# Starting a mixture of experts before its routing has ended: 71 expert blocks in two parts of 25 and 46, with 28 result places and no barrier

## The chip, the cores and the metric

One Trainium2 chip, one NeuronCore of it (core 0). The metric is the device time of one execution in microseconds; the time of the kernel before is the median of three runs. Engines are named as in the profile: PE (TensorE), PEld (its weight loads), DVE (VectorE), ACT (ScalarE), POOL (GpSimd), SP (SyncE, which here only issues DMAs).

## The reference

x is (128, 64, 128) float32, so 8192 tokens of width 128. Four layers, each a gated cross attention on a context of the same shape and a gated feed-forward. The change touches the fourth layer's feed-forward and what runs around it:

```python
x = x + tanh(g_xattn[3]) * L3_xattn(layernorm(x), ctx, ctx)     # 16 heads, per sequence of 64
xn = layernorm(x)
probs = softmax(xn @ router_w.T)                # 8 experts
p, i = top_k(probs, 2); p = p / (p.sum() + 1e-8)
out = sum over the two chosen experts e of  p_e * (new_gelu(xn @ w1[e].T + b1[e]) @ w2[e].T + b2[e])
x = x + tanh(g_ffn[3]) * out                    # hidden width 512
```

The first layer's feed-forward is a mixture of experts too (SwiGLU, plus a shared expert); the second and third are dense.

## The kernel before

x stays in SBUF (x_sb: 64 tiles of 128 tokens). Attention goes through CHUNKS = 16 chunks u of four tiles, each with four steps s; all engines run hand-written in-order programs that meet at semaphores. In attention_routed(3) the routing of the finished tokens is woven into the same turns: chunk c = u - 3 is transposed and gets its logits (turn_x, route, logits_out), and for each group g of eight tiles DVE picks the two experts in 32 small dependent steps, each with a wait for the one before (shifted, probabilities, first_choice, second_choice, counts, gates, places; all have line L2062 in the profile), PE computes ranks (rank), and POOL scatters the normalised rows into the experts' regions of the DRAM buffer xg (scatter, two indirect DMAs for each k; 64 values of k, eight to a group). Routing lags, so the turns run to u = 20: u = 16 to 20 have no attention in them.

Before the change this is followed by block_table(3) on DVE (L2268): 18 small dependent steps that turn the counts of tokens per expert into a table of NB = 71 blocks (of 256 rows of one expert each), by which rows and weights are fetched. Then all five engines meet at barrier 6. POOL reaches it only after its last scatter, as it scatters in attention_routed and not behind the barrier as in the first layer. Then experts(3):

- SP fetches the 256 rows of block j into xin (ring of RBUF = 3, 132 KB, L490). It waits until block j - 3 was transposed and its four "rows" steps are done.
- ACT fetches the expert's weights (ring of WBUF = 4, 578 KB, L1224), evicts the transposed rows (L1215) and does four Gelus a block (L1248).
- PE: for each j: turn_x(j+1) (L1695), up(j) (L1717, eight matmul records), down(j-1) (L1730, sixteen).
- DVE: result(j-1) adds the bias (L2339) and multiplies with the gate (L2342) into ysb, then rows(j+1), four steps on 128x2 (L2322 to L2327) that compute the target rows yidx and gates ygate. rows(j) waits until the results of block j - 3 have landed in DRAM, as yidx, ygate and ysb are rings of three.
- POOL scatters each block's results to the DRAM buffer yg with two indirect DMAs (L781).

When all have landed, SP reads yg back (L508), POOL and DVE add it to x, and ACT writes the output, sixteen pieces in turn.

The functions named inverse, normalise, out_proj and x_update finish a chunk's attention: its weighted values go to DRAM (L922) and back (vsum, heads_in, L389), ACT takes the reciprocal by Ln and Exp (L934, L936), DVE multiplies (aT, L1884), PE projects (L1410), DVE adds to x (L1890).

## Time and profile before

| | us |
|---|---|
| median of 3 runs | 2740.33 (2736.38 to 2758.74) |
| the profiled execution | 2747.52 |
| its span | 2745.6 |
| mean granted clock of PE | 0.922 of 2.4 GHz |
| busy in the span: PE, DVE, ACT, POOL | 2288.2, 1563.9, 1410.4, 961.8 |

The span is the profiled execution from its first to its last instruction; 1.9 us of its time lie outside. The last third of a millisecond, from the end of the fourth attention on, is the part that the change touches, and all rows below but four are from it.

### The profile page before, as it was taken

What the parts mean: (1) busy time and instruction counts of PE and PEld (TensorE: products, weight loads), DVE (VectorE), ACT (ScalarE), POOL (GpSimd) and SP (SyncE); (2) the same over time, 40 slices, a digit from 0 to 9 for tenths busy, and PEclk for the clock granted to TensorE, in tenths of its full rate; (3) what the DMA queues carried; (4) which work ended last, traced back from release to release, by engine and by line L of the source; (5) the groups of instructions that cost most, each with busy time, mean ns of one, the idle gap of its engine ahead of it and who ended that gap; (6) DMA issues with size and microseconds to landing.
All of it is one profiled execution on the core that took longest, in us unless ns stands there. A gap on an engine that the chain in (4) does not pass through costs nothing. (4 is left out here: it accounts for less than half of the span.)

```text
span 2745.6 us, 65883 instructions
## 1 busy us (share of the span) xinstructions
PE 2288.2 (83%) x23798; PEld 1662.2 (61%) x23798; DVE 1563.9 (57%) x4193; ACT 1410.4 (51%) x2147; POOL 961.8 (35%) x1041
## 2 busy tenths in 40 slices
PE   5888783899996999789999998999688887179993
PEld 3555552599984555567777774555455554078993
DVE  5788886544444888622222225899778887323333
ACT  3666562333333777644454455777567665034441
POOL 4447676444443222100000000122212456734455
PEclk8999885899998999989999999999799998589997
DMA  3322222266663444456000001333222332156777
GB/s 101 103 83 79 79 73 81 77 195 204 211 198 98 121 115 118 125 237 295 3 0 0 0 0 53 101 106 102 68 67 84 95 94 97 50 184 205 223 223 242
DMA packets 180687, 315.05 MB, mean 115 GB/s; under 512 B 27985, under 2 KB 102745, under 8 KB 179482
## 3 DMA queue, kind: packets, MB, share of 16 engines
q1 hardware_dynamic: 116658, 152.24, 19.0%
q10 hardware_dynamic: 46528, 123.96, 13.5%
q0 software_dynamic: 17280, 35.95, 3.8%
q8 instruction: 134, 2.20, 0.3%
q14 instruction: 87, 0.71, 0.1%
HBM read 221.60 MB, written 112.59 MB: 122 GB/s over the span
## 5 line engine op out<-in xcount | busy, mean ns | idle before, releaser
L1876 DVE TENSOR_REDUCE mx<-psS 128x16 f32<-128x1024 f32 x256 | 312.5, 1221 | 203.5 <-PE psS L1361 195.4
L781 POOL DMA_INDIRECT yg<-ysb,yidx x284 | 275.5, 970 | 342.9 <-DVE ysb L2336 150.9
L1372 PEld LDWEIGHTS psT<-ident,work 128*128 128x128 f32 x2048 | 238.5, 147 | 169.9 <-ACT work L901 85.4
L1361 PE MATMUL psS<-kexp,qT 64*64 64x512 f32 x2048 | 290.4, 637 | 50.6 <-DVE work L1878 36.9
L909 ACT ACTIVATE work<-psT 128x1024 f32<-128x1024 f32 x256 | 261.0, 1020 | 134.0 <-PE psT L1372 131.1
L1878 DVE TENSOR_TENSOR work<-psS,mx 128x1024 f32<-128x1024 f32 x256 | 313.4, 1224 | 8.8
L901 ACT ACTIVATE work<-work 128x1024 f32<-128x1024 f32 x256 | 269.6, 1053 | 87.9 <-DVE work L1878 72.6
L1372 PE MATMUL psT<-ident,work 128*128 128x128 f32 x2048 | 288.0, 286 | 31.5 <-ACT work L901 16.9
L568 POOL TENSOR_TENSOR ve<-mv,eps 128x4 f32<-128x4 f32 x81 | 16.2, 200 | 816.6 <-DVE mv L1810 816.0
L1730 PEld LDWEIGHTS psY<-w_ffn,work 128*128 128x128 f32 x1988 | 244.7, 192 | 13.1 <-issue 4.3
L1730 PE MATMUL psY<-w_ffn,work 128*128 128x128 f32 x1988 | 246.4, 276 | 3.7 <-DVE ysb L2336 1.8
L706 POOL DMA_INDIRECT xg<-gio,posi x192 | 191.7, 998 | 107.0 <-issue 55.6
L1388 PE MATMUL psO<-work,v 128*32 128x64 f32 x8192 | 179.4, 229 | 13.4 <-issue 8.9
L1388 PEld LDWEIGHTS psO<-work,v 128*32 128x32 f32 x8192 | 134.4, 114 | 60.6 <-issue 57.7
L1763 PEld LDWEIGHTS psO<-w_ffn,work 128*128 128x128 f32 x1024 | 131.6, 192 | 59.6 <-issue 49.7
L1763 PEld LDWEIGHTS psY<-w_ffn,work 128*128 128x128 f32 x1024 | 131.9, 192 | 53.5 <-issue 53.5
L1821 DVE TENSOR_SCALAR xn<-x_sb,mv,rstd 128x128 f32<-128x128 f32 (+1 forms) x324 | 122.6, 441 | 41.7 <-POOL rstd L570 41.7
L1162 ACT ACTIVATE work<-psT,b 128x512 f32<-128x512 f32 x128 | 88.0, 687 | 103.7 <-PE psT L1753 103.5
L2322 DVE TENSOR_TENSOR yflag<-xin,eb 128x2 f32<-128x2 f32 x142 | 23.1, 163 | 202.7 <-DMA yg<-ysb,yidx 169.0
L1162 ACT ACTIVATE work<-psS,b 128x512 f32<-128x512 f32 x128 | 87.0, 686 | 100.4 <-PE psS L1753 100.3
L1753 PE MATMUL psS<-xT,w_ffn 128*128 128x512 f32 x256 | 131.6, 606 | 5.7 <-SPq L256 5.7
L1763 PE MATMUL psO<-w_ffn,work 128*128 128x128 f32 x1024 | 133.3, 276 | 2.9 <-ACT work L1162 2.9
(259 smaller groups left out, 4283.4 us busy)
## 6 DMA issues: line engine op xcount, KB each, us to landing
w_ffn<-in_wmoe ACTq DMA_DIRECT2D x71, 578.0 KB
w_ffn<-in_wmoe ACTq DMA_DIRECT2D x71, 576.0 KB
xg<-in_pads SPq DMA_DIRECT2D x8, 4356.0 KB
rawd<-raw ACTq DMA_DIRECT2D x64, 512.0 KB
vsum<-rawd SPq DMA_DIRECT2D x128, 256.0 KB
xin<-xg SPq DMA_DIRECT2D x142, 132.0 KB
ctxT<-in_ctxT SPq DMA_DIRECT2D x64, 256.0 KB
kexp<-kT SPq DMA_DIRECT2D x1016, 16.0 KB
```

The lines of the kernel that those rows point to most:

```text
L706: e.indirect_dma_start(out=xg[lay], out_offset=bass.IndirectOffsetOnAxis(ap=posi[:, g, c, t:t + 1], axis=0), in_=ring[g % 4][:, t, :], in_ ...
L781: e.indirect_dma_start(out=yg, out_offset=bass.IndirectOffsetOnAxis(ap=yidx[:, b, t:t + 1], axis=0), in_=ysb[:, b, t, :], in_offset=None, ...
L901: e.activation(sc[:, s % 2], sc[:, s % 2], ACT.Exp).then_inc(p_ok, 1)
L909: e.activation(pT[:, s % 2, :], psT[:, :], ACT.Copy).then_inc(pt_ok, 1)
L1162: e.activation(hbuf[:, n % 4, :], psU[n % 4], ACT.Gelu, bias=b1[:, hb:hb + 1]).then_inc(f["act_ok"], 1)
L1361: m = e.matmul(psS[64 * half:64 * half + 64, 512 * k:512 * k + 512], qT[64 * k:64 * k + 64, b, c:c + SEQ], kexp[64 * k:64 * k + 64, b, :, ...
L1372: m = e.transpose(psT[:, r * P:(r + 1) * P], sc[:, s % 2, 2 * r:2 * r + 2, :].rearrange("p a b -> p (a b)"), ident[:, :])
L1388: m = e.matmul(psO[32 * c:32 * c + 32, to:to + 64], v2[:, b, 2 * s + half, 64 * c + 32 * hi:64 * c + 32 * hi + 32], pT[:, s % 2, at:at + 6 ...
L1730: mm = e.matmul(psY[:, t * D:(t + 1) * D], mh[:, b, k * SLOT + t * P:k * SLOT + (t + 1) * P], w[:, d0 + k * D:d0 + (k + 1) * D], start=(k ...
L1763: m = e.matmul(y[:, t * D:(t + 1) * D], hbuf[:, n % 4, t * P:(t + 1) * P], w_ffn[:, 2048 + hb * D:2048 + (hb + 1) * D], start=(hb == 0 and ...
L1876: e.tensor_reduce(mx[:, :], src, AX, ALU.max).then_inc(s_max, 1)
L1878: e.tensor_tensor(sc[:, s % 2], src, over_keys(mx[:, :]), ALU.subtract).then_inc(s_sub, 1)
```

## The change

The fourth layer's experts are cut in two. From the counts after four of eight groups (4096 tokens) a first table of NA = 25 blocks is made, all of them full blocks of rows that are already scattered (first_table, 18 steps on DVE in the four steps of turn 15; rank adds one matmul and ACT one copy for the counts). PE, ACT and DVE then work on blocks 0 to 9 in turns 16 to 20, two in a turn, at s = 1 and s = 3, between the routing of the last groups. SP fetches the rows of the first three blocks ahead of the last chunk's vsum. Block_table(3) and barrier 6 are gone; the second table, for 46 blocks, is made by second_table in nine pieces of two steps, one ahead of each of blocks 10 to 18. The rows of block 25 wait for all scatters. POOL scatters the rest of the rows first, from k = 40 on held back by the number of blocks transposed (the last, k = 63, by that of 21), and only then the results, block by block; so results are kept in 28 places (yidx3, and ysb3 in the key and value buffers of attention), and rows(j) waits for the results of block j - 28 instead of j - 3. The transposed rows of an expert block go to psQ instead of psX, as psX is in use by routing.

```diff
+NA = 4 * GT * P * 2 // SLOT - (E - 1)
+TAIL = 10
+RES3 = 28
...
+        yidx3 = sb("yidx3", [P, RES3, 2], I32)
+        ysb3 = [kexp[:, k // 8, k // 2 % 4, 256 * (k % 2):256 * (k % 2) + 256].rearrange("p (t d) -> p t d", t=2) if k < 16
+                else v2[:, (k - 16) // 8, (k - 16) % 8, :].rearrange("p (t d) -> p t d", t=2) for k in range(RES3)]
...
+                if lay == 3:
+                    experts(3, 0, RBUF)
                 heads_in(None, CHUNKS - 1)
                 sp.wait_ge(kexp_in, 16 * H * CHUNKS * (lay + 1))
...
-            def experts(lay):
+            def experts(lay, lo, hi):
                 m = MO[lay]
-                if lay == 0:
-                    sp.wait_ge(pad_done, 16 * E)
-                else:
-                    sp.wait_ge(m["tab"], 1)
-                for k in range(4):
-                    sp.wait_ge(m[f"sd{k}"], 16 * 2 * GT * (NG // 4))
+                def dispatched(n):
+                    for k in range(4):
+                        sp.wait_ge(m[f"sd{k}"], 16 * 2 * GT * n)
                 def rows_in(j):
                     b = j % RBUF
+                    if lay == 3 and j in (0, NA):
+                        sp.wait_ge(m["tabA" if j == 0 else "tab"], 1)
+                    row = sp.value_load(table[0:1, j, 0:1], min_val=0, max_val=XROWS - SLOT)
                     if j >= RBUF:
                         sp.wait_ge(m["t_ps"], j - RBUF + 1)
                         sp.wait_ge(m["row"], 4 * (j - RBUF + 1))
-                    row = sp.value_load(table[0:1, j, 0:1], min_val=0, max_val=XROWS - SLOT)
-                    sp.dma_start(xin[:, b, :, :], xg[lay][bass.ds(row, SLOT), :].rearrange("(t p) d -> p t d", p=P))                        .then_inc(xl[b], 16)
-                for j in range(NB):
+                    if lay == 3 and j in (0, NA):
+                        dispatched(1 if j == 0 else 2)
+                    sp.dma_start(xin[:, b, :, :], xg[lay][bass.ds(row, SLOT), :].rearrange("(t p) d -> p t d", p=P))\
+                        .then_inc(xl[b], 16)
+                if lay == 0:
+                    sp.wait_ge(pad_done, 16 * E)
+                    dispatched(2)
+                for j in range(lo, hi):
                     rows_in(j)
+                if hi < NB:
+                    return
...
+                if lay == 3:
+                    done = 8 * (NG - 3)
+                    for k in range(first, done):
+                        scatter(k)
+                    for k in range(done, 8 * NG):
+                        if k == done + 2:
+                            norm(CHUNKS - 1)
+                        e.wait_ge(m["t_ps"], 1 + (k - done) * 7 // 8)
+                        scatter(k)
+                    for j in range(NB):
+                        result_out(3, j)
+                    return
...
-            def results_out(lay):
-                m = MO[lay]
-                for j in range(NB):
-                    e.wait_ge(m["y_ok"], j + 1)
-                    b = j % RBUF
-                    for t in range(2):
-                        e.indirect_dma_start(out=yg, out_offset=bass.IndirectOffsetOnAxis(ap=yidx[:, b, t:t + 1], axis=0),
-                                             in_=ysb[:, b, t, :], in_offset=None, bounds_check=YROWS - 1)\
-                            .then_inc(ys[b], 16)
+            def result_out(lay, j):
+                e.wait_ge(MO[lay]["y_ok"], j + 1)
+                b = j % RBUF
+                if lay == 3 and j >= RBUF:
+                    e.wait_ge(ys[b], 2 * row_count(3, j - RBUF))
+                place = yidx[:, b, :] if lay == 0 else yidx3[:, j % RES3, :]
+                value = ysb[:, b, :, :] if lay == 0 else ysb3[j % RES3]
+                for t in range(2):
+                    e.indirect_dma_start(out=yg, out_offset=bass.IndirectOffsetOnAxis(ap=place[:, t:t + 1], axis=0),
+                                         in_=value[:, t, :], in_offset=None, bounds_check=YROWS - 1)\
+                        .then_inc(ys[b], 16)
+            def results_done(lay):
                 for b in range(RBUF):
                     e.wait_ge(ys[b], 32 * (1 + lay // 3) * len(range(b, NB, RBUF)))
...
+                    if lay == 3 and g == 4:
+                        e.activation(tcnt[:, :], psX[:, 2 * GT * E:2 * GT * E + E], ACT.Copy)
...
+                        if lay == 3 and s % 2 == 1 and not inside:
+                            j = 2 * (u - CHUNKS) + s // 2
+                            experts(3, j, j + 1)
...
-                        e.activation(xgT[:, j % 2, :], psX[:, 0:SLOT], ACT.Copy).then_inc(m["t_sb"], 1)
+                        e.activation(xgT[:, j % 2, :], psQ[:, 0:SLOT], ACT.Copy).then_inc(m["t_sb"], 1)
...
+                    if lay == 3 and j in (0, NA):
+                        e.wait_ge(m["tabA" if j == 0 else "tab"], 1)
...
-            barrier(e, 6)
-            experts(3)
+            experts(3, TAIL, NB)
...
+                    if lay == 3 and g == 4:
+                        e.matmul(psX[:, 2 * GT * E:2 * GT * E + E], ones16[:, :], macc[:, 1, 0, :], start=True, stop=True)
...
+                        if lay == 3 and u == CHUNKS - 1:
+                            first_table(s)
+                        if lay == 3 and s % 2 == 1 and not inside:
+                            j = 2 * (u - CHUNKS) + s // 2
+                            experts(3, j, j + 1)
...
+            def first_table(part):
+                m = MO[3]
+                k = [[0, 4, 8, 12][part]]
+                def step(fn, *args):
+                    if k[0] > 0:
+                        e.wait_ge(m["ta"], k[0])
+                    fn(*args).then_inc(m["ta"], 1)
+                    k[0] += 1
+                kk = tcon[:, 0:32].rearrange("p (a b) -> p a b", a=1).broadcast_to([P, E, 32])
+                low = tcon[:, 32 + NB:].rearrange("p (a b) -> p a b", a=E)
+                cmp32 = w_ffn[:, 0:32 * E].rearrange("p (a b) -> p a b", a=E)
+                sq = w_ffn[:, 32 * E:32 * E + E * E].rearrange("p (a b) -> p a b", a=E)
+                ge = w_ffn[:, 512:512 + NA * E].rearrange("p (a b) -> p a b", a=NA)
+                gn = w_ffn[0:1, 1024:1024 + NA * E].rearrange("p (a b) -> p a b", a=NA)
+                if part == 0:
+                    e.wait_ge(m["rk"], 5)
+                    step(e.tensor_scalar, ta[:, 0, 0:E], tcnt[:, :], float(1 - SLOT), None, ALU.add)
+                    step(e.tensor_tensor, cmp32, ta[:, 0, 0:E].rearrange("p (a b) -> p a b", b=1).broadcast_to([P, E, 32]),
+                         kk, ALU.is_gt)
+                    step(e.tensor_reduce, ta[:, 1, 0:E], cmp32, AX, ALU.add)
+                    step(e.tensor_tensor, sq, ta[:, 1:2, 0:E].broadcast_to([P, E, E]), low, ALU.mult)
+                if part == 1:
+                    step(e.tensor_reduce, ta[:, 4, 0:E], sq, AX, ALU.add)
+                    step(e.tensor_scalar, ta[:, 2, 1:E + 1], ta[:, 4, 0:E], float(NA), None, ALU.min)
+                    step(e.tensor_tensor, ta[:, 3, 0:E], ta[:, 2, 1:E + 1], ta[:, 2, 0:E], ALU.subtract)
+                    step(e.tensor_tensor, ge, ta[:, 2:3, 1:E + 1].broadcast_to([P, NA, E]),
+                         tcon[:, 32:32 + NA].rearrange("p (a b) -> p a b", b=1).broadcast_to([P, NA, E]), ALU.is_le)
+                if part == 2:
+                    step(e.tensor_tensor, gn, ge[0:1], ta[0:1, 3:4, 0:E].broadcast_to([1, NA, E]), ALU.mult)
+                    step(e.tensor_reduce, eb[:, 0, 0:NA], ge, AX, ALU.add)
+                    step(e.tensor_scalar, eb[:, 1, 0:NA], eb[:, 0, 0:NA], -1.0, float(E), ALU.mult, ALU.add)
+                    step(e.tensor_reduce, tj[:, 1, 0:NA], gn, AX, ALU.add)
+                if part == 3:
+                    step(e.tensor_tensor, tj[:, 2, 0:NA], tcon[0:1, 32:32 + NA], tj[:, 1, 0:NA], ALU.subtract)
+                    step(e.tensor_scalar, tj[:, 3, 0:NA], eb[0:1, 0, 0:NA], float(REGION), None, ALU.mult)
+                    step(e.scalar_tensor_tensor, tj[:, 4, 0:NA], tj[:, 2, 0:NA], float(SLOT), tj[:, 3, 0:NA], ALU.mult, ALU.add)
+                    step(e.tensor_copy, table[:, 0:NA, 0], tj[:, 4, 0:NA])
+                    step(e.tensor_scalar, tj[:, 0, 0:NA], eb[0:1, 0, 0:NA], float(P), None, ALU.mult)
+                    step(e.tensor_copy, table[:, 0:NA, 1], tj[:, 0, 0:NA])
+                    e.wait_ge(m["ta"], k[0])
+                    e.drain().then_inc(m["tabA"], 1)
+            def second_table(part):
+                m = MO[3]
+                k = [2 * part]
+                NR = NB - NA
+                def step(fn, *args):
+                    e.wait_ge(m["cnt_ps"], 1 + k[0])
+                    fn(*args).then_inc(m["cnt_ps"], 1)
+                    k[0] += 1
+                kk = tcon[:, 0:32].rearrange("p (a b) -> p a b", a=1).broadcast_to([P, E, 32])
+                low = tcon[:, 32 + NB:].rearrange("p (a b) -> p a b", a=E)
+                cmp32 = work[:, 2048:2048 + 32 * E].rearrange("p (a b) -> p a b", a=E)
+                sq = work[:, 2560:2560 + E * E].rearrange("p (a b) -> p a b", a=E)
+                ge = work[:, 3072:3072 + NR * E].rearrange("p (a b) -> p a b", a=NR)
+                gn = work[0:1, 3584:3584 + NR * E].rearrange("p (a b) -> p a b", a=NR)
+                if part == 0:
+                    step(e.tensor_copy, tn[:, 0, :], psO[:, 0:E])
+                    step(e.tensor_tensor, cmp32, tn[:, 0, :].rearrange("p (a b) -> p a b", b=1).broadcast_to([P, E, 32]),
+                         kk, ALU.is_gt)
...
+                if part == 8:
+                    step(e.tensor_scalar, tj[:, 0, NA:], eb[0:1, 0, NA:], float(E - 1), float(P), ALU.min, ALU.mult)
+                    step(e.tensor_copy, table[:, NA:, 1], tj[:, 0, NA:])
+                    e.wait_ge(m["cnt_ps"], 1 + k[0])
+                    e.drain().then_inc(m["tab"], 1)
...
-                        e.wait_ge(ys[b], 2 * row_count(lay, j - RBUF))
+                    ring_ = RBUF if lay == 0 else RES3
+                    place = yidx[:, b, :] if lay == 0 else yidx3[:, j % RES3, :]
+                    if j >= ring_:
+                        e.wait_ge(ys[(j - ring_) % RBUF], 2 * row_count(lay, j - ring_))
                     e.tensor_tensor(flag, xin[:, b, :, D], eb[:, 1, j:j + 1].broadcast_to([P, 2]), ALU.is_equal).then_inc(m["row"], 1)
                     e.wait_ge(m["row"], 4 * j + 1)
-                    e.tensor_tensor(yidx[:, b, :], xin[:, b, :, D + 1], flag, ALU.subtract).then_inc(m["row"], 1)
...
+                        value = ysb3[j % RES3]
+                        e.tensor_tensor(value, y, wg[:, wb, 1028:1156].rearrange(
                             "p (a d) -> p a d", a=1).broadcast_to([P, 2, D]), ALU.add).then_inc(m["b_ok"], 1)
                         e.wait_ge(m["b_ok"], j + 1)
-                        e.tensor_tensor(ysb[:, b, :, :], ysb[:, b, :, :], gate_, ALU.mult).then_inc(m["y_ok"], 1)
-                rows(0)
-                for j in range(NB):
+                        e.tensor_tensor(value, value, gate_, ALU.mult).then_inc(m["y_ok"], 1)
...
-            block_table(3)
-            barrier(e, 6)
-            experts(3)
+            for part in range(9):
+                second_table(part)
+                experts(3, TAIL + part, TAIL + part + 1)
+            experts(3, TAIL + 9, NB)
```

## Rows read from the trace of the kernel before

**Rows 1.** Busy us of each engine by stretch; then PEclk, DMA share, GB/s

```profile
2320.00:2356.00 36.00, 12.14 (x72) 10.27 (x71) 20.25 (x92) 4.87 (x13) 24.53 (x27) 0.50 0.21 72
2356.00:2412.00 56.00, 0.34 (x2) 0.29 (x3) 8.59 (x32) 0.22 (x1) 35.82 (x37) 0.50 0.20 63
2412.00:2702.00 290.00, 274.17 (x1846) 254.31 (x1845) 98.92 (x425) 133.11 (x356) 135.81 (x140) 0.97 0.67 208
2705.00:2746.00 41.00, 0.00 (x0) 0.00 (x0) 13.01 (x16) 0.00 (x0) 21.19 (x16) 0.50 0.95 308
```

**Rows 2.** The chain that ended last, 2320 to 2412: start, us, what

```profile
2325.20 5.40 DMA vsum<-rawd
...
2387.50 19.29 POOLq L256
```

**Rows 3.** Timeline of turns 15 to 20: start, us, engine line op

```profile
2307.85 1.09 PE L1361 MATMUL psS<-kexp,qT 64*64 64x512 f32 x8 [2.52 <-DVE work L1878]
...
2324.63 0.60 ACT L1075 ACTIVATE v<-psX 128x512 f32<-128x512 f32 x1 [2.92 <-issue]
...
2337.22 0.74 DVE L1890 SCALAR_TENSOR_TENSOR x_sb<-psX,tg,x_sb 128x512 f32<-128x512 f32 x1
...
2358.23 0.19 PE L1627 MATMUL psO<-macc,ones 128*128 128x8 bf16 x1 [2.27 <-issue]
```

**Rows 4.** First and last step of the block table: first layer's, then fourth's

```profile
464.43 0.16 DVE L2268 COPY tn<-psO 128x8 f32<-128x8 f32 x1
...
471.25 0.15 DVE L2268 TENSOR_TENSOR padrow<-tn,rbc 1x8 int32<-1x8 f32 x1
...
2367.31 0.15 DVE L2268 COPY tn<-psO 128x8 f32<-128x8 f32 x1
...
2391.66 0.15 DVE L2268 TENSOR_TENSOR padrow<-tn,rbc 1x8 int32<-1x8 f32 x1 [1.20 <-DVE table L2268]
```

**Rows 5.** Timeline of the experts' start, DMA issues of ACT and SP among it

```profile
2407.50 3.60 ACTq L1224 DMA_DIRECT2D w_ffn<-in_wmoe  x4
...
2409.11 2.02 SPq L490 DMA_DIRECT2D xin<-xg  x3
...
2417.31 3.62 PE L1717 MATMUL psS<-xgT,w_ffn 128*128 128x256 f32 x8
...
2427.02 1.95 PE L1730 MATMUL psY<-w_ffn,work 128*128 128x128 f32 x16
```

**Rows 6.** The chain that ended last, in steady blocks: start, us, what

```profile
2498.16 1.73 PE psT L1717 x8
...
2528.02 1.73 PE psT L1717 x8
```

**Rows 7.** Who waited for whom in the experts: us in total, times, longest

```profile
DVE yflag L2322 <- DMA yg<-ysb,yidx: 104.6, 61, 4.7
...
PE psX L1695 <- DMA xin<-xg: 7.8, 6, 3.4
```

**Rows 8.** Timeline of the experts' end

```profile
2698.38 2.02 PE L1730 MATMUL psY<-w_ffn,work 128*128 128x128 f32 x16 [0.61 <-issue]
...
2705.69 29.05 SPq L508 DMA_DIRECT2D work<-yg  x16
```

**Rows 9.** Timeline of POOL: first and last of 32 row scatters

```profile
2362.09 0.97 POOL L706 DMA_INDIRECT xg<-w_ffn,posi  x1 [0.30 <-issue]
...
2401.82 0.97 POOL L706 DMA_INDIRECT xg<-gio,posi  x1 [0.30 <-issue]
```

**Rows 10.** POOL's result scatters: all (ns min/median/max), and one behind a wait

```profile
L781 POOL DMA_INDIRECT yg<-ysb,yidx x142: 966/970/979, 2427.0 to 2703.4; - x142
...
2445.62 0.97 POOL L781 DMA_INDIRECT yg<-ysb,yidx  x1 [0.71 <-issue]
```

**Rows 11.** Timeline of ACT in the second feed-forward: a change of tables

```profile
1317.80 1.28 ACT L1150 ACT_TABLE_LOAD   x1
1319.09 0.23 ACT L1150 ACTIVATE rt<-rt 128x32 f32<-128x32 f32 x1
```

98 lines of the change are left out of this document (66 added, 32 removed).

## The prediction

> **What bounds the kernel now.** I read the busy time by stretch first, then the chain that ended last, then the timeline of the stretches that the change touches. The kernel runs through phases; only the last three matter here. From 2320 to 2412 the last routing, the block table and the barrier leave PE almost idle: 12.1 us busy in the first 36 us and 0.3 us in the next 56, at the lower of its two clock levels (granted 0.50, so 1.2 GHz) [rows 1]. The chain shows what ends this stretch: POOL's scatters of rows (the last begins at 2401.82 [rows 9]) and the wait at its drain and barrier, 19.29 us in the chain [rows 2]. DVE's block table ends some 10 us earlier, at 2391.8 [rows 4]. From 2412 to 2702 the experts run: PE is busy 274 of 290 us, with the clock granted at 0.97, DVE 99, ACT 133, POOL 136 [rows 1]; PE bounds them. In steady blocks the up matmuls of block j and of block j + 8 start at 2498.16 and 2528.02, which makes 29.86 / 8 = 3.73 us a block [rows 6]. From 2705 on the results are read and written with the DMA engines busy at 0.95 [rows 1]; nothing in the change touches that, and I take its 40 us as they are.
>
> **The sum is made for one number:** when SP begins to read the results back, 2705.69 before [rows 8]. What it moves, the whole moves.
>
> **The tail, turns 16 to 20.** The first table's 18 steps lie in turn 15. At the first layer's rate of (471.25 - 464.43) / 17 = 0.40 us a step [rows 4], 12 steps that come before the last part of the turn cost 4.8 us; most are shorter than the wide ones of that table and DVE has some idle time there, but PE waits there for DVE (2.52 us [rows 3]), so they are on the path: I take 2 us, between 0 and 5. Next the last chunk's weighted values. Before, they are back in SBUF at 2325.20 + 5.40 = 2330.6 [rows 2], and ACT's inverse begins. Now two things stand ahead. SP issues three fetches of rows, 2.02 us [rows 5], ahead of the load of vsum. And ACT, which is in order, has block 0 ahead of inverse: from its copy at 2324.63 [rows 3], plus the 2 us, it needs 0.6 for that copy, 3.60 for the four weight issues, then up(0) on a slow PE 3.62 [rows 5], a table load 1.28 [rows 11], 2.3 for transposes and Gelus (an estimate: ACT's 133.1 us over 71 blocks are 1.9 a block [rows 1], and 0.4 for PE's transposes), and a load back, 1.28: 2339.3. That is 8.7 us later than 2330.6, and it hides SP's 2 us. Then x_update(15), at 2337.22 before [rows 3], stands behind DVE's result(0), and that behind transpose, up(1) and down(0) on PE: 3.62 and about 3.6 at the low clock and 1 us more, of which some 1.5 us lie beside DVE's own routing steps: 6.7 us. So x_update(15) comes at about 2337.2 + 15.4 = 2352.6.
>
> From there eight blocks (2 to 9) share four turns with the routing of two groups. PE needs 8 x 3.73 = 29.9 us for the blocks and about 6 us for its routing matmuls (half of the 12.1 us in the first row [rows 1]). Both Exps of the softmax now stand between Gelus, so four more table loads of 1.28 us [rows 11], half of them hidden behind PE: 2.6 us. For hand-overs between engines in lock step I add 3 us. That gives 2352.6 + 41.5 = 2394 for the end of slot 9. Bounds: if all PE idle time of 2320 to 2356 (23.9 us [rows 1]) took up block work, the old end of PE's routing, 2358.4 [rows 3], plus 37.3 less 23.9 gives 2372. If the eight blocks all ran at the low clock, at 3.62 against 1.9 us for each half (the down half at the high level is 1.95 [rows 5]), 8 x 3.44 = 28 us more, 2422. The first stretch [rows 1] is bound by a chain through DVE and ACT, the engines that the blocks use too, which is nearer to a sum than to full overlap; so I stay at 2394.
>
> On the table loads the trace shows 1.28 us, the next activation starting 0.01 us behind and no idle time ahead [rows 11]. The Trainium skill, ScalarE: Activation LUTs, What ACT_TABLE_LOAD costs, adds a drain of about 1.38 us to each switch to another set; six extra switches would make it 8 us more, 2675 instead of 2667, if all lay on the path. The trace doesn't show that drain, and no term here uses it.
>
> **Blocks 10 to 70.** 61 x 3.73 = 227.5 us. The wait of rows(j) for the results of block j - 3 (104.6 us of DVE's waiting [rows 7]) is gone; it cost PE only by way of SP, whose fetch stands behind rows(j - 3): PE waited 7.8 us for rows [rows 7], 10 us with small waits behind DVE. With the ring of 28, half of it goes, as the transfers themselves stay: I leave 5 us, between 0 and 10. DMA traffic rises with the pace, from 208 GB/s at 290 / 71 = 4.08 us a block to 227 at 3.73, share 0.73 for 0.67; the last stretch moves 308 at 0.95 [rows 1], so there is room. Second_table puts 18 steps into nine blocks, 0.8 us each at 0.40 a step; DVE is busy 99 of 290 us [rows 1], and that idle time hides them; without it they would cost 7 us. PE ends at 2394 + 227.5 + 5 = 2626.5.
>
> **POOL.** Its scatters of rows are held back to the last blocks: k = 63 waits for the transpose of block 20, nine slots on, 2394 + 33.6 = 2427.6, and ends 2.6 us later, 2430.2. Only then come 142 result scatters. At (2401.82 - 2362.09) / 31 = 1.28 us each [rows 9] they take 182 us, to 2612. PE's end is 14 us later, so POOL catches up just before the end, and the last results trail PE as before, 2705.69 - 2700.40 = 5.3 us [rows 8]. DVE's new wait, rows(28) for the results of block 0, passes: block 0 is scattered at 2433 and landed some 5 us on, slot 27 comes at 2457, and POOL is the faster from there. Queued behind that wait would be result(j) and so PE. SP's wait for all scatters at block 25 passes too: they have landed at about 2435, and the block is due on PE at 2394 + 14 x 3.73 = 2446, less a fetch of some 7 us. It is close, but at most 2 us are at stake.
>
> **Sum.** 2626.5 + 5.3 = 2632, against 2705.7: 74 us less. The profiled execution, 2747.5, becomes 2674; it stood 7.2 us above the median, so the median becomes 2740.3 - 73.7 = 2667.
>
> **Rivals.**
> 1. POOL sets the end (chance 0.15). One scatter behind a semaphore shows a gap of 0.71 us in place of 0.30 [rows 10]. If each pair pays it, a pair is 0.97 + 0.71 + 0.97 + 0.30 = 2.95 us, 71 of them 209 us, the end 2642 with 2 us of landing: 2677. If in addition the landing of block j - 3 is late (the new wait on ys), up to 2690. Against it: 32 scatters in a row keep 1.28 us across two group waits. All 142 took 966 to 979 ns with DVE a third busy [rows 10]. The Trainium skill, SBUF — State Buffer, Who interferes with whom, says that DVE in a two-port mode blocks GpSimd fully, which would stretch scatters under DVE's work; in these rows it doesn't show, and the times above do without it.
> 2. The tail is dearer (0.22): slow clock and lock step on four engines, to the bound of 2422 and 28 us more: 2695. The granted 0.50 from 2320 to 2356 speaks for it [rows 1]; that PE would be busy over two thirds of the time speaks against. Here belongs too that the change doesn't do what it says, the ten blocks only waiting for the routing: 2358.4 + 10 x 3.73 and a start of 13 us, 2409, so 2682.
> 3. The tail is cheaper (0.11): 2372 gives 2645.
> 4. Slower than before (0.05): the dependent steps run at the rate of the fourth layer's table, (2391.66 - 2367.31) / 17 = 1.43 us a step against 0.40 for the same code in the first layer [rows 4]. I can't say what makes the difference; before it cost nothing, as POOL was later. Now the steps of routing in the tail (76) and both tables (36) stand between blocks: 112 x 1.03 = 115 us, 2782. It is slower than before from 72 slow steps on, by over 1% from 98.
>
> **How the numbers follow.** Forecast 2667, own range 2655 to 2680, chance 0.47. With rivals 1 to 3 the range is 2640 to 2705; rival 4 and the ends of the others are left out, under 0.2. A change within 1% is about what can't be told from none for this kernel: that ends at 2713. Faster by more 0.91, within 0.05, slower 0.04.
>
> **What would show it.** Slot 9's down matmuls near 2394 on the timeline, and x_update(15) near 2353; table loads in turns 16, 17 and 19; blocks at 3.73 us and PE's wait for rows under 8 us; POOL without idle time from 2430 until just before the end; SP's read back at 2632. If POOL is still busy 10 us after PE's last matmul, rival 1 holds; if DVE's steps are 1.4 us apart, rival 4. Wrong altogether would be a long stall at block 25 or 28, or weights that PE waits for.

## The result and the profile after

Timed beside each other on the same chips, the changed kernel takes 2730.43 us (median of 15 runs, 2722.55 to 2740.48) and the kernel before 2745.02 us (15 runs). The ratio is 0.9943, 95% interval 0.9925 to 0.9960: 0.6% faster, where the forecast was 2667 us with a range of 2640 to 2705. The profiled execution took 2722.86 us, its span 2720.9.

By stretches the profile after reads (busy us of PE, PEld, DVE, ACT, POOL, each with its instructions; then PEclk, DMA share, GB/s):

```profile
2356.00:2412.00 56.00, 48.99 (x340) 44.93 (x338) 26.53 (x121) 25.00 (x64) 29.52 (x31) 0.97 0.57 183
2412.00:2500.00 88.00, 42.17 (x254) 37.89 (x254) 15.21 (x69) 18.85 (x50) 54.66 (x57) 0.73 0.39 123
2500.00:2600.00 100.00, 99.92 (x695) 94.16 (x694) 35.31 (x162) 49.30 (x134) 51.50 (x55) 1.00 0.71 229
2600.00:2680.00 80.00, 74.46 (x516) 68.94 (x514) 26.63 (x118) 35.26 (x96) 41.70 (x43) 1.00 0.63 197
2680.00:2721.00 41.00, 0.00 (x0) 0.00 (x0) 13.00 (x16) 0.00 (x0) 21.22 (x16) 0.50 0.96 309
```

The change does what it says: from 2356 to 2412, where PE had worked 0.34 us [rows 1], it now works 49 us. From 2500 on blocks run at the steady pace, and the last stretch is as before. The second row is the odd one. In its 88 us PE is busy 42, DVE and ACT are idler than in any other row that has blocks in it, the DMA engines are at 0.39, and only POOL is busy. The timeline of DVE, PE, ACT and POOL there (start us, us, engine line op, in brackets the idle time before it and who ended it):

```profile
2431.06 0.42 DVE L2491 TENSOR_TENSOR v<-psY,w_ffn 128x256 f32<-128x256 f32 x1 [2.21 <-PE psY L1778]
...
2470.58 0.42 DVE L2491 TENSOR_TENSOR v<-psY,w_ffn 128x256 f32<-128x256 f32 x1 [38.11 <-remote]
...
2487.68 0.42 DVE L2491 TENSOR_TENSOR v<-psY,w_ffn 128x256 f32<-128x256 f32 x1 [15.68 <-remote]
...
2431.92 1.95 PE L1778 MATMUL psY<-w_ffn,work 128*128 128x128 f32 x16
2433.70 0.38 PE L1743 MATMUL psQ<-ident,xin 128*128 128x128 f32 x2
2433.92 1.89 PE L1765 MATMUL psT<-xgT,w_ffn 128*128 128x256 f32 x8
2471.16 3.75 PE L1778 MATMUL psY<-w_ffn,work 128*128 128x128 f32 x16 [35.34 <-issue]
...
2477.58 0.38 ACT L1255 ACTIVATE xgT<-psQ 128x256 f32<-128x256 f32 x1 [38.47 <-issue]
...
2430.74 0.97 POOL L812 DMA_INDIRECT yg<-kexp,yidx  x1 [0.30 <-issue]
...
2480.48 0.97 POOL L812 DMA_INDIRECT yg<-v,yidx  x1 [0.30 <-issue]
2489.36 0.97 POOL L812 DMA_INDIRECT yg<-v,yidx  x1 [7.91 <-DVE v L2494]
```

DVE's result(19) waits 38 us for the down matmuls of block 19 (L1778), which by PE's own row had run from 2431.92 to 2433.87. ACT waits 38 us for a transpose (L1743) that ran at 2433.70. PE waits for DVE's result. Nobody is missing data; everybody is missing word from PE. POOL meanwhile issues 40 scatters of kept results, one each 1.275 us, from 2430.74 to 2481.45; some six microseconds after it first stands still, all engines run again.

The trace also records when each semaphore was updated. The counters that PE raises at the end of an up half (two for each block) and of a down group, in us:

```
up half:  2427.50 2428.37 | 2435.38 2438.25 | 2486.05 2487.50 | 2487.76 2487.82
down:     2427.36 2431.04 | 2470.56 2487.66 | 2492.21 2496.08 2499.87
```

All 71 updates of the down groups are on record and 123 of the 142 of the up halves, so I match the latter by the Gelus that wait for them, which start up to 0.1 us behind. Up(19) starts at 2426.46 and its two updates stand at 2427.50 and 2428.37, 1.0 and 1.9 us behind. Up(20) starts at 2430.19; 2435.38 and 2438.25 are 5.2 and 8.1 us behind. Up(21) starts at 2433.92; 2486.05 and 2487.50 are 52 and 54 us behind. The down group of block 19 ended at 2433.87; its update is recorded at 2470.56, and DVE starts 0.02 us later. The next ones trickle in at 2486 and 2487.5, and once POOL has stood still, three come within 0.2 us. So PE's semaphore updates are delivered late, in their order, while POOL issues scatters without a pause. Word of the DMAs is not late: result 3's two scatters end at 2439.35 and 2440.62 and the updates of their landing stand from 2440.44 and 2441.71 on, 1.1 us behind.

The end keeps its shape, as in [rows 8] (last down matmuls on PE; SP's first read-back):

```profile
2673.79 2.02 PE L1778 MATMUL psY<-w_ffn,work 128*128 128x128 f32 x16 [1.20 <-issue]
...
2681.09 28.99 SPq L526 DMA_DIRECT2D work<-yg  x16
```

**A common origin.** Executions differ by some 20 us in the phases ahead of the change. I therefore count from x_update(13), the last point that the change doesn't touch: DVE's row at 2307.62 before and here

```profile
2299.78 0.74 DVE L1939 SCALAR_TENSOR_TENSOR x_sb<-psX,tg,x_sb 128x512 f32<-128x512 f32 x1
```

From it to the read-back it was 2705.69 - 2307.62 = 398.1 us before, is 2681.09 - 2299.78 = 381.3 us now, and should have been 398.1 - 73.7 = 324.4 us. Of the 24.7 us between the two spans 7.8 come from ahead of that point and 16.8 from the stretch that is changed. The prediction is 57 us short.

### The profile page after: what moved, and what is told of

Same layout as the page of the kernel before. It is cut to its first block and busy times, and to the rows that moved or that the text cites. A ratio compares the mean times of both kernels' runs of the same rounds, so it can differ in the third digit from the quotient of the medians.

```text
span 2720.9 us, 65950 instructions
## 1 busy us (share of the span) xinstructions
PE 2288.5 (84%) x23799; PEld 1661.5 (61%) x23799; DVE 1560.0 (57%) x4211; ACT 1419.5 (52%) x2155; POOL 962.1 (35%) x1042
## 5 line engine op out<-in xcount | busy, mean ns | idle before, releaser
L1778 PE MATMUL psY<-w_ffn,work 128*128 128x128 f32 x1988 | 251.0, 279 | 46.6 <-issue 37.7
L1778 PEld LDWEIGHTS psY<-w_ffn,work 128*128 128x128 f32 x1988 | 247.7, 195 | 59.2 <-issue 45.3
L812 POOL DMA_INDIRECT yg<-ysb,yidx x142 | 137.8, 970 | 177.3 <-DVE ysb L2487 152.0
L1813 PE MATMUL psY<-w_ffn,work 128*128 128x128 f32 x1024 | 132.4, 275 | 0.0
```

The source lines that it names most:

```text
L812: e.indirect_dma_start(out=yg, out_offset=bass.IndirectOffsetOnAxis(ap=place[:, t:t + 1], axis=0), in_=value[:, t, :], in_offset=None, bou ...
L1778: mm = e.matmul(psY[:, t * D:(t + 1) * D], mh[:, b, k * SLOT + t * P:k * SLOT + (t + 1) * P], w[:, d0 + k * D:d0 + (k + 1) * D], start=(k ...
L1813: m = e.matmul(y[:, t * D:(t + 1) * D], hbuf[:, n % 4, t * P:(t + 1) * P], w_ffn[:, 2048 + hb * D:2048 + (hb + 1) * D], start=(hb == 0 and ...
```

## The experiments

All but the fourth are the changed kernel with the edit shown. "The burst" is POOL's run of result scatters at the start, and a "software DMA" one that POOL issues, as all scatters are. "From the origin" is the time from x_update(13) to the read-back.

### Pauses in the burst, and the burst moved

`e1_paced`, in POOL's last loop:

```
     for j in range(NB):
+        e.wait_ge(m["t_ps"], 22 + j * 46 // 70)
         result_out(3, j)
```

> The changed kernel with one wait more: ahead of result j, POOL waits until TensorE has turned 22 + j*46/70 blocks, so that the 20 results kept by then go out two scatters at a time with pauses between, spread over all blocks, and not in one run of 40. Theory: in the changed kernel's trace TensorE, VectorE and ScalarE stop from 2436 to 2488 us although nothing that they wait for is open, and this goes with POOL issuing 40 scatters (and the last row scatters before them) without a pause, 1.275 us each; with pauses the stop of some 50 us is gone, the time falls from 2730 to 2675 to 2690 us, and results are read back 45 to 55 us earlier. Rival A (the place of the results in the key and value buffers, or the block at which they start, makes the stop): the stop stays, 2725 to 2735 us. Rival B (POOL's total work decides): 2730 us or more, as POOL ends later.

2707.6 us (4 runs), ratio 0.9885 (0.9862 to 0.9909); 370.2 us from the origin. The full stop is gone and PE works 77.2 of the 88 us where it had worked 42.2:

```profile
2412.00:2500.00 88.00, 77.22 (x499) 69.87 (x497) 25.87 (x118) 35.85 (x95) 53.25 (x55) 0.96 0.67 203
2500.00:2600.00 100.00, 80.62 (x533) 73.44 (x534) 28.29 (x126) 39.86 (x106) 59.34 (x62) 0.97 0.61 188
```

But in the second row PE is busy 80.6 where it had been 99.9, so only part was won. 46/70 was my slip: it asks POOL for 70/46 x 2.55 = 3.88 us of work a block of 3.73 us, and POOL goes on in runs of six scatters with pauses of 2.1 us. Rival A is out.

`e2_moved` holds the whole burst back:

```
+    e.wait_ge(m["t_ps"], 27)
     for j in range(NB):
         result_out(3, j)
```

> The changed kernel, but POOL holds every result back until TensorE has turned 27 blocks, and then scatters the kept ones without a pause. Theory: blocks 20 to 26 run at 3.73 us each, without the stop at 2436 us; the stop begins some 5 to 10 us after the later start of the scatters (near 2455 us), and is longer, as 26 results wait: 26 * 2.55 = 66 us of unbroken issuing, a stop of 55 to 62 us, time 2730 to 2745 us. Rival A (something at block 20 itself, whatever POOL does): the stop stays at block 20, near 2436 us. Rival C (it was chance in one trace): no stop, time near 2680 us.

2736.83 us (10 runs), ratio 0.9987 (0.9967 to 1.0006). The burst begins at 2456.44, and the chain of what ended last shows two stops from 2461 on:

```profile
2457.36 2.60 PE psY L1779 x16
2459.99 0.43 DVE v L2492
...
2461.31 33.85 another core or an unknown queue
...
2496.54 33.09 another core or an unknown queue
```

The blocks from 20 on, where the changed kernel had stopped, ran on until 2460; the stop came 5 us behind the burst's start and grew with it to 67 us. It belongs to the burst, not to a block or a buffer.

`e3_breaks`: ahead of results 4, 8, ..., 24,

```
+        if j % 4 == 0 and 0 < j < 28:
+            e.wait_ge(ys[(j - 1) % RBUF], 2 * row_count(3, j - 1))
```

> The changed kernel, where ahead of results 4, 8, 12, ..., 24 POOL also waits until the scatters of the result before have landed, a pause of one or two us after every 8 scatters (10 us). It tells the length of the unbroken run from the share of the time that POOL issues. Theory (it is the unbroken run; what the other engines lack gets through in each pause): the stop is cut into pieces of at most 5 us each, time 2680 to 2705 us. Rival D (it is POOL's share of the time, still 85 to 90 per cent): the stop stays nearly whole, 2720 to 2730 us.

2716.69 us (4 runs), ratio 0.9926 (0.9898 to 0.9954); 373.1 us from the origin. The chain:

```profile
2431.78 9.39 another core or an unknown queue
...
2446.94 6.00 another core or an unknown queue
...
2458.22 6.64 another core or an unknown queue
...
2505.08 16.88 another core or an unknown queue
```

Each pause of some 2 us lets about two blocks through; then PE's word is missing again for 6 to 9 us, and for 17 us after the last break: seven pieces with 58.9 us in all, where I had given at most 5 us to each. The stop is cut up, not removed. The time lies between the two theories, nearer to D, POOL's share.

### The same thing in the kernel before

`e4_quiet` is the kernel before, where the last 28 row scatters wait for the block table:

```
+    if lay == 3 and c == 0:
+        e.wait_ge(m["tab"], 1)
     scatter(k)
```

> The kernel before, but the last 28 row scatters (14 of POOL's steps of two) wait until the block table is made. Theory (unbroken issuing by POOL also slowed the kernel before): the 18 steps of the block table take about 0.40 us each as in layer 0, so 7 us in place of 24.4 us, and ScalarE's and TensorE's work around it has no gaps of its own; the experts begin when the 28 late scatters are out, 36 us after the table, so the whole takes 2745 to 2755 us. Rival E (the steps are slow for a reason of their own, the sizes or the place of their operands): the steps stay at 1.43 us each.

2744.11 us (one run; I had given 2745 to 2755). DVE's table on the timeline, with POOL still issuing until 2359.4 and idle from there:

```profile
2357.36 0.42 DVE L2270 TENSOR_REDUCE tn<-work 128x8 f32<-128x256 f32 x1 [0.27 <-DVE work L2270]
2358.75 0.23 DVE L2270 TENSOR_TENSOR work<-tn,tcon 128x64 f32<-128x64 f32 x1 [0.97 <-DVE tn L2270]
2360.15 0.22 DVE L2270 TENSOR_REDUCE tn<-work 128x8 f32<-128x64 f32 x1 [1.17 <-DVE work L2270]
2360.40 0.75 DVE L2270 TENSOR_TENSOR work<-tn,tcon 128x568 f32<-128x568 f32 x1
...
2365.36 0.15 DVE L2270 TENSOR_TENSOR padrow<-tn,rbc 1x8 int32<-1x8 f32 x1
```

While POOL issues, the steps of the table, each of which waits for DVE's own semaphore, start 0.7 to 2.0 us apart, the last two of these waits 1.40 us each; from 2360.4 on each follows within 0.04 us of its forerunner's end, and 13 steps take 5.1 us. The whole table takes 10.9 us, not the 7 expected, as its first five steps fell beside scatters; with POOL issuing throughout it had taken 24.4 us [rows 4]. Rival E is out: the slow steps of [rows 4] were the first sign of the same delay, and it reaches DVE's updates too.

### Issuing, or what is issued

`e13_few` lets the first 20 results' scatters write 16 rows in place of 128, so the rest of these rows isn't written:

```
-    ...IndirectOffsetOnAxis(ap=place[:, t:t + 1], ...), in_=value[:, t, :], ...
+    n = 16 if lay == 3 and j < 20 else P
+    ...IndirectOffsetOnAxis(ap=place[0:n, t:t + 1], ...), in_=value[0:n, t, :], ...
```

> The changed kernel, where the scatters of results 0 to 19 (the 40 that were kept) write 16 rows each in place of 128, so the rest of these rows isn't written; their count and place in POOL's order stay. It tells POOL's issuing as such from the rows that a scatter hands to the DMA engines. If each scatter still keeps POOL for some 1.27 us and the mere issuing delays TensorE's semaphore updates, the stop from 2434 us on stays, 2720 to 2735 us. If it is the rows (128 addresses read and 128 transfers each), the stop is gone or under 10 us: 2675 to 2695 us; POOL may then also need less than 1.27 us a scatter, and its backlog of 20 results is gone sooner than in 51 us.

2726.41 us (9 runs), ratio 0.9937 (0.9916 to 0.9958). A scatter still takes POOL 0.85 us (timeline), and the chain holds one stop of 50 us:

```profile
2433.32 0.85 POOL L813 DMA_INDIRECT yg<-kexp,yidx  x1 [0.30 <-issue]
```

```profile
2429.81 49.84 another core or an unknown queue
2479.68 0.44 DVE v L2492
```

An eighth of the rows changes nothing, so the rows that a scatter hands to the DMA engines are not the cause. What is left is the issuing by POOL, or what every scatter brings whatever its rows, such as the 16 counts by which its landing raises a semaphore; no run tells these two apart.

This trace holds a second thing, which goes against a simple reading. The stop outlasts the unbroken issuing:

```profile
2461.12 0.85 POOL L813 DMA_INDIRECT yg<-kexp,yidx  x1 [0.30 <-issue]
...
2467.09 0.85 POOL L813 DMA_INDIRECT yg<-v,yidx  x1 [1.96 <-issue]
...
2471.28 0.85 POOL L813 DMA_INDIRECT yg<-v,yidx  x1 [1.94 <-issue]
```

From 2462.9 to 2477.7 POOL issues four pairs, 4.2 us from one to the next, with gaps of 1.9 us between them; from 2462.5 to 2479.5 it is busy 6.82 of 17 us, a share of 0.40. Why it slows down the trace doesn't show. PE's word, due at 2431, still comes only at 2479.7, 2 us behind the last of these scatters. Behind a long burst such gaps let nothing through here, while the breaks of e3_breaks, of the same length, did.

### How much of a gap it takes

`e6_fill` makes POOL do work of its own between pairs of scatters:

```
     result_out(3, j)
+    if j > 0:
+        e.wait_ge(m["idle"], j)
+    e.memset(idle[:, :], 0.0).then_inc(m["idle"], 1)      # 128x512
```

> The changed kernel, where POOL fills a tile of 128x512 that nobody reads after every two scatters (0.52 us in the trace of before), so the scatters go in twos with a gap of about 0.8 us in place of 0.3 us, and POOL never waits for another engine there. It tells a gap in the issuing of software DMAs from a wait. Theory (a gap is enough for the other engines' updates): no stop of 38 us; blocks of 3.7 to 4.5 us while the backlog lasts, POOL's results take 71 * 3.1 = 220 us from 2430 us, time 2695 to 2715 us. Rival (POOL must stand still at a wait; its own work keeps the others out as its DMAs do): the stop of TensorE stays and grows with the burst, 2730 us or more.

`e9_ones` has a fill of 128x256 behind every single scatter, `e15_wide` two fills of 128x512 behind every pair.

> The version in which POOL fills an unread tile after every two scatters, changed to a fill of half the size (128x256) after every single scatter. The issuing of software DMAs is then broken up into single ones; POOL's work stays within 5 per cent of that version's. If the length of an unbroken run of scatters is what delays TensorE's semaphore updates, blocks come near 3.73 us while the backlog lasts and the time is 2685 to 2700 us; if the share of POOL's time in scatters is what counts, the blocks stay at some 4.2 us and the time is that version's, 2700 to 2712 us.

> The changed kernel with two fills of 128x512 (1.08 us) after every two scatters, so a gap of 1.25 us and 0.3 us in 3.5 us: POOL issues 56 per cent of the time, as against 66 per cent with one fill, 71 per cent with a fill of half the size, and 76 per cent without. If TensorE's updates get through by POOL's share of time in issuing, blocks are at 3.73 to 3.85 us while the backlog lasts, TensorE ends at 2625 to 2640 us, and POOL's results, 71 * 3.5 = 249 us from 2430 us, end at 2679 us and set the time, 2722 to 2732 us. If blocks stay at 4.2 us the share is not what decides.

`e12_late_fill` has 128x256 behind every pair, and the later weights of the next section.

> The changed kernel with a fill of 128x256 (0.33 us) after every two scatters and the weights of blocks 1 to 3 behind the Gelu of block 0: the better half of what was measured so far, with a smaller gap. POOL needs 71 * 2.8 = 199 us from 2430 us, and TensorE's blocks take 4.2 to 4.6 us while the backlog lasts; what one wins the other loses, so 2700 to 2712 us, 1.0 to 1.4 per cent below the kernel before. Under 2695 us would say that POOL's work sets the time alone.

POOL's rows in e6_fill and e12_late_fill:

```profile
2465.35 0.98 POOL L816 DMA_INDIRECT yg<-kexp,yidx  x1 [0.17 <-issue]
2466.63 0.97 POOL L816 DMA_INDIRECT yg<-kexp,yidx  x1 [0.30 <-issue]
2467.61 0.54 POOL L778 MEMSET idle<- 128x512 f32 x1
2468.31 0.98 POOL L816 DMA_INDIRECT yg<-kexp,yidx  x1 [0.17 <-issue]
```

```profile
2466.32 0.98 POOL L816 DMA_INDIRECT yg<-kexp,yidx  x1 [0.17 <-issue]
2467.60 0.97 POOL L816 DMA_INDIRECT yg<-kexp,yidx  x1 [0.30 <-issue]
2468.57 0.34 POOL L778 MEMSET idle<- 128x256 f32 x1
2469.07 0.98 POOL L816 DMA_INDIRECT yg<-kexp,yidx  x1 [0.16 <-issue]
```

A pair takes 2.96 us in the first, 2.75 us in the second. The table sets POOL's share of time in scatters beside what PE got done, its down matmuls (16 a block, so 171 at 3.73 us a block). Both are taken over the 40 us that begin 10 us behind POOL's first result scatter, as that one starts anywhere from 2427 to 2456 us.

| kernel | scatters | share | down matmuls | from the origin, us | ratio |
|---|---|---|---|---|---|
| changed kernel | unbroken, 2.55 us a pair | 0.76 | 16 | 381.3 | 0.9943 |
| e2_moved | unbroken, 2.55 us a pair | 0.76 | 16 | 394.6 | 0.9987 |
| e12_late_fill | pairs, 2.75 us | 0.71 | 32 | 377.1 | 0.9918 |
| e9_ones | single, 2.94 us for two | 0.67 | 96 | 370.2 | 0.9904 |
| e6_fill | pairs, 2.96 us | 0.66 | 112 | 365.9 | 0.9889 |
| e16_best (below) | pairs, 3.1 us | 0.64 | 140 | 355.0 | 0.9848 |
| e3_breaks | runs of eight | 0.63 | 112 | 373.1 | 0.9926 |
| e13_few | 2.31 us a pair, then 4.2 | 0.62 | 0 | 378.9 | 0.9937 |
| e5_pace34 (below) | runs of two to six | 0.61 | 154 | 364.3 | 0.9882 |
| e1_paced | runs of six | 0.58 | 128 | 370.2 | 0.9885 |
| e15_wide | pairs, 3.68 us | 0.54 | 169 | 396.3 | 0.9956 |
| before | pairs, one a block | 0.48 | 160 | 398.1 | 1 |

At shares of 0.76 and 0.71 PE stands nearly still; at two thirds it does some 0.6 of its work; near one half the delay is gone. e9_ones and e6_fill have nearly the same share in runs of one and of two, and their 96 and 112 are one group of 16 apart, which is the grain of this count. The share isn't the whole of it: e13_few stands still at 0.62, behind its burst. e6_fill came out as expected: 2706.18 us (4 runs), 0.9863 to 0.9916. e9_ones was taken for the run's length and showed the share, yet its 2719.33 us (ratio 0.9874 to 0.9934) lie above the 2700 to 2712 I had given. e15_wide confirms that blocks run at 3.73 us and POOL then ends last, but dearer than reckoned, as a pair took 3.68 us and not 3.5: 2749.46 us (10 runs; ratio 0.9933 to 0.9979) beside 2757.18 us of the kernel before, on a chip that was slower for both; by the ratio that is 2728 us on 2740.33, within the 2722 to 2732 I had given. e12_late_fill (2721.45 us, 6 runs; 0.9892 to 0.9944) missed: I had expected blocks of 4.2 to 4.6 us, and the stop was nearly whole. That the curve is so steep between 0.71 and 0.66 I had not seen.

`e5_pace34` has `22 + j * 3 // 4` in e1's wait.

> The changed kernel, POOL paced as in the first paced version but a little wider: result j waits until 22 + j*3/4 blocks are turned, so at most four scatters for each three of them, 10.2 us of issuing in 11.2 us. The first paced version asked for more than POOL can do (3.88 us of issuing for each 3.73 us), and its trace shows blocks of 4.9 us while POOL works off its backlog. Theory (TensorE's semaphore updates are recorded late while POOL issues without a pause, and in proportion to the unbroken time): between 2430 and 2600 us a block takes 3.9 to 4.5 us, TensorE ends its last block some 10 to 20 us earlier than there, some 6 results are left for behind it (15 us), time 2695 to 2710 us. If POOL's total work alone set the time: 2715 us or more.

2707.02 us (4 runs), ratio 0.9882 (0.9861 to 0.9904), 364.3 us from the origin. Its 154 down matmuls at a share of 0.61 lie between those of e16_best and e15_wide, as for even gaps. The runs of six of e1_paced (128 at 0.58) and of eight of e3_breaks (112 at 0.63) lie below them. Whether clumping costs something beyond the share is thus left open.

`e10_early` (e6_fill, with results 0 to 8 between the last row scatters):

> The fill version (0.52 us of fill after every two scatters), and nine of the results go out between the last row scatters, one behind every second step from the seventh on, where POOL now waits for TensorE. POOL then has 62 results left behind the rows in place of 71. If POOL's end is what sets the time of the fill version (it ended at 2655 us, 3 us behind TensorE), the time falls by up to 9 * 2.97 = 27 us less the delay of the rows, 2685 to 2700 us. If what POOL issues costs TensorE the same wherever it is put, the tail's blocks get slower by as much and the time stays at 2700 to 2712 us.

2717.85 us (4 runs), ratio 0.9888 (0.9868 to 0.9909), 371.8 us from the origin. PE is busy 57.16 us from 2356 to 2430 where e6_fill had 67.39, and 52.87 us in the same stretch counted from the origin (2366.1 to 2440.1). What POOL issues earlier costs PE there; the time is above the range I gave.

### The first weights and the read-back of the weighted values

In the changed kernel's chain the read-back of vsum is the longest piece of turn 16:

```profile
2321.21 13.14 DMA vsum<-rawd
2334.37 0.63 ACT rden L969
```

`e7_late` lets ACT issue weights 1 to 3 behind the Gelu of block 0:

```
-    for j in range(WBUF):
+    for j in range(WBUF if lay == 0 else 1):
         weights_in(j)
...
     act.then_inc(m["act_ok"], 1)
+    if j == 0:
+        for k in range(1, WBUF):
+            weights_in(k)
```

> The changed kernel, where ScalarE issues the weights of blocks 1 to 3 behind the Gelu of block 0 and not ahead of it; those of block 0 stay. In the changed kernel's trace the four weight loads go out at 2318.7 us and the read-back of the weighted values, issued at 2320.5 us, takes 13.1 us in place of 5.4 us; the last output projection waits for it. Theory: the read-back takes 5 to 8 us again and x_update(15) comes 4 to 7 us earlier in its turn; of the end this gives 0 to 7 us, as POOL's burst begins when rows are out: 2722 to 2730 us. Rival: the read-back is slow for the block's rows or its own queue, and stays at 12 us or more.

2722.08 us (5 runs), ratio 0.9941 (0.9912 to 0.9970): no difference from the changed kernel. vsum is no longer in the chain, but Ln starts only 2.5 us earlier, 32.1 us from the origin (2334.35 - 2302.28) in place of 34.6, now because ACT comes to it late, behind block 0's transposed rows, table load and Gelus:

```profile
2328.23 1.28 ACT L1292
...
2333.05 0.64 ACT L969
...
2334.35 0.63 ACT rden L969
```

All but some 2 us of the 13 were covered by ACT's own block 0, as the prediction had counted, and 2 us of the interval between x_update(13) and (15) went. The read-back's own duration stays unknown here. `e8_late34` joins it to e5's pacing.

> Both of the last two kinds together: the weights of blocks 1 to 3 behind the Gelu of block 0, and result j held until 22 + j*3/4 blocks are turned. If the two gains add: 3 to 7 us below the version that is only paced in this way, 2690 to 2705 us. If POOL is by now what ends last, the earlier start is lost: the same time as that version.

2707.09 us (4 runs), ratio 0.9874 (0.9851 to 0.9898), 364.0 us from the origin against 364.3: no gain.

### The burst left out, and the best version

`e14_skip` leaves out the scatters of results 0 to 19 (so these rows are not combined rightly), and lowers the semaphore counts by them:

```
-    for j in range(NB):
+    for j in range(20, NB):
         result_out(3, j)
```

> The changed kernel without the scatters of results 0 to 19 at all (these rows of the output are not combined rightly): POOL goes from the last row scatter to result 20, so its burst of 40 scatters is gone, and nothing else is changed. It tests whether the burst is the whole of what the prediction missed. If it is, blocks run at 3.73 us from block 20 on, TensorE ends some 45 to 51 us before it did in the changed kernel (2675.8 us), at 2625 to 2632 us, and the time is 2674 to 2690 us, at the forecast of 2667 us to within its upper terms. If more is wrong (rows not there at block 25, a wait at block 28, dearer steady blocks), 2695 us or more.

2687.77 us (4 runs) beside 2757.18 us of the kernel before on a chip that was slower for both: ratio 0.9738 (0.9683 to 0.9794), which is 2668.5 us on the 2740.33 us of the prediction. The time itself lies within the 2674 to 2690 I gave. The busy times by stretch, and the end on the timeline:

```profile
2430.00:2500.00 70.00, 70.00 (x488) 66.08 (x487) 25.54 (x118) 34.18 (x94) 32.23 (x34) 1.00 0.77 230
```

```profile
2633.67 2.02 PE L1778 MATMUL psY<-w_ffn,work 128*128 128x128 f32 x16 [0.61 <-issue]
...
2640.97 29.81 SPq L526 DMA_DIRECT2D work<-yg  x16
```

PE is busy all the time, and the read-back comes 2640.97 - 2311.58 = 329.4 us from the origin: 51.9 us earlier than in the changed kernel, and 5.0 us behind the 324.4 us of the prediction.

`e16_best` has e6's fill with 128x640 and e7's later weights.

> The changed kernel with a fill of 128x640 (about 0.65 us) after every two scatters, and the weights of blocks 1 to 3 behind the Gelu of block 0. POOL then issues some 63 per cent of the time. With a fill of 0.54 us (66 per cent) TensorE and POOL ended within 6 us of each other at 2655 to 2660 us, with one of 1.08 us TensorE ended at 2642 us and POOL only at 2712 us. If TensorE's delay falls steadily with POOL's share, both end near 2650 us here and the time is 2696 to 2704 us; if two thirds is already the best, 2704 to 2712 us.

2714.47 us (6 runs) beside 2756.16 us: ratio 0.9848 (0.9813 to 0.9883), 355.0 us from the origin, 26 us less than the changed kernel. The absolute time lies above what I wrote, as this chip was slow for both kernels; relative to the kernel before, it is by its median the fastest version that computes everything, 1.5% under it where the change alone is 0.6% under it. With most of the other paced versions' the interval overlaps.

## Why the prediction was wrong

**The direction and the base hold.** The change starts ten blocks in the tail, and leaving the burst out gives 329.4 us where 324.4 were predicted.

**Tail.** Step by step, counted from x_update(13): x_update(15) was due 45.0 us on (2352.6 - 2307.62) and came 46.5 on (2346.26). Slot 9 was due 41.4 us behind that and ended 45.2 us behind it, at 2391.5. Together 5.3 us dearer. Of this, 1.3 us is a table load that the prediction left out: it counted one load ahead of the inverse, and Ln and Exp took one each (2328.46 and 2335.02, 1.28 us). The total is well inside the bounds of 2372 and 2422; rivals 2 and 3 are out. The stretch has small stops of the same kind, such as 5.86 us at 2355.98 that the chain ascribes to "another core or an unknown queue".

**Blocks 10 to 70: the step that failed.** "61 x 3.73 = 227.5 us" and 5 us of waits, 232.5 us. Measured: from 2391.5 to PE's end at 2675.8, 284.3 us, 51.8 us more. Of these, 49.2 us lie between the down updates at 2431.04 and 2487.66 (56.6 us for two blocks that need 7.5), and 2.2 us in hiccups at 2412 to 2420. The other blocks take 3.73 us each, with some 5 us for waits and the last down group, as assumed.

**POOL: wrong in what it does to others.** The prediction let 142 scatters go out at 1.28 us each, without idle time until just before the end, and asked only when POOL would be done. The first 40 did go out at 1.275 us; then, as PE had stopped, there was nothing left to scatter, POOL stood idle from 2481.45 on for 7.9 us, and from there it followed DVE block by block. That unbroken issuing costs the other engines their semaphore updates was no term of the sum and no rival. Rival 1 (POOL's end sets the time) is wrong as well: PE ended at 2675.8 and POOL's last scatter began at 2678.81, trailing it as before.

**The sign that I had and misread.** Rival 4 rested on 1.43 us a step against 0.40 [rows 4], with "I can't say what makes the difference; before it cost nothing, as POOL was later". In those same microseconds POOL issued 32 scatters in a row [rows 9]; e4_quiet shows that this was the difference. I priced the rate as a property of the steps (115 us, chance 0.05) and not as the mark of an engine that the change was about to run without a pause for 50 us more, beside the experts. With POOL's share as the variable, the place to price was the burst: 40 scatters x 1.28 = 51 us in which little moves.

**The waits I named.** DVE's rows(28) and SP's wait at block 25 passed, as stated; in the changed kernel the stop lay ahead of both and hid them, but e14_skip, without it, has no delay there either (down groups 24 to 28 start 3.73 us apart, 2462.2 to 2477.2). "A long stall at block 25 or 28" was named as what would be wrong altogether; it came at block 19 and from no wait of the program.

**The other reading.** The Trainium skill, Runtime: NRT & Kernel Launch, Instruction fetch mechanics, says that a sequencer fetches its next page of instructions over a DMA queue of its own while it runs the present one, which is mostly hidden. A fetch held up by POOL's scatters would stop engines as well. The two instruction queues from 2428 to 2492 (packets, MB, share of the 16 DMA engines):

```profile
q8 instruction: 1, 0.02, 0.1%
q14 instruction: 1, 0.01, 0.0%
```

One fetch each in 64 us: the first starts at 2432.81, ahead of the stop, and takes 0.99 us, the second at 2474.98 takes 0.31 us. So no fetch was slow once it had begun; one that was asked for late would not show. Against this reading stands also that DVE starts 0.02 us after the late update, with its instruction at hand. For some part of it stands that single matmuls of one up group, with no wait between them, run at 2481.83 and 2483.93. The update is shown to be late; where in the chip it waits is not. The Trainium skill, SBUF — State Buffer, Who interferes with whom, says that VectorE in a two-port mode and GpSimd block each other fully, whichever issues first holding the shared ports. It is not that here: all 142 result scatters of the changed kernel take 966 to 981 ns whatever DVE does, DVE issues nothing during the stop, and TensorE is held up too.

## What to carry to other kernels

Look not only at when a queue of software DMAs is done, but at what the other engines do while it is issued back to back: here TensorE's semaphore updates came 37 to 54 us late at a share of 0.76, PE stood nearly still down to 0.71, and near one half, in even gaps, nothing was late. If results must wait for their scatters, spread these evenly with gaps from the first on (behind a burst, e13_few's pairs at a share of 0.40 let nothing through), and read any dependent steps that are oddly slow beside a busy POOL as the same effect. A backlog is a debt to price at its worst: n scatters kept back can cost n x 1.28 us of all engines.

## What the runs showed of the hardware

- A scatter of 16 rows keeps POOL 0.85 us and one of 128 rows 0.97 us, and both delay the others (0 and 16 down matmuls in 40 us, where 171 fit). A gap filled with a POOL fill serves the other engines no worse than a wait (e16_best 140 at a share of 0.64, e3_breaks 112 at 0.63).
- Dependent steps on DVE that wait for DVE's own semaphore start on average 1.43 us apart beside back-to-back scatters [rows 4], and within 0.04 us of the last one's end without (e4_quiet).
- With PE idle in the stop its granted clock fell to 0.50: that is its value from 2471 to 2475, where the group at 2471.16 took 3.75 us in place of 1.95, and it was 1.00 again from 2492.5 on.
- Ln and Exp of the softmax's inverse took no table load in the kernel before (2330.63 and 2331.29). Once Gelus stand ahead of them, they take one of 1.28 us each, at 2328.46 and 2335.02, not one for the two.
